# Layer norm in groups of four tiles, each followed by its projections, and head 0's values inside the first attention slot

**Trace summary.** How to read it: one execution, slowest core, us unless ns; L and a number is a source line. 1 busy time by engine, 2 the same in 40 slices (tenths; PEclk the granted TensorE clock), 3 DMA queues, 4 the chain that set the end, 5 groups by cost and what they waited for, 6 DMA issues and landing times.

```text
span 3264.0 us, 49921 instructions; the slowest of 8 cores (3251.2 to 3264.0 us)
## 1 busy us (share of the span) xinstructions
PE 2922.6 (90%) x14168; PEld 1362.7 (42%) x14168; DVE 1806.3 (55%) x3969; ACT 912.1 (28%) x1459; POOL 1547.7 (47%) x1612
## 2 busy tenths in 40 slices
PE   3889999999999998757888759899999999999987
PEld 2434444444444443224545334344444444444433
DVE  5845556555655554354565566555555556555544
ACT  2022222222222222315555021222222222222232
POOL 1155656565565645630110211555556555656464
PEclk9999999999999999877999879999999999999999
DMA  6233434453433423520110321454445454423154
GB/s 188 76 84 81 94 78 91 81 94 82 90 85 85 88 50 77 96 69 1 40 46 21 88 61 25 86 88 87 92 85 93 86 88 81 97 79 85 36 75 129
DMA packets 205161, 257.68 MB, mean 79 GB/s; under 512 B 12768, under 2 KB 132192, under 8 KB 204896
## 3 DMA queue, kind: packets, MB, share of 16 engines
q1 hardware_dynamic: 133376, 174.11, 19.6%
q10 hardware_dynamic: 71520, 80.39, 17.1%
HBM read 245.54 MB, written 8.91 MB: 78 GB/s over the span
## 4 chain that ended last, share of the span: by engine, by line
PE 69%; DVE 10%; DMA 7%; issue 7%; ACT 4%; POOL 2%; DVEq 0%; ACTq 0%; POOLq 0%; SPq 0%
PE psp L503 58%; PE psb L503 5%; PE pbb L503 5%; DMA STG<-fo 4%; DVE ARN L1049 2%; DVE VACC L1034 1%; DVE U L1088 1%; DVE SCR L942 1%; POOL SCR L461 1%; ACT ARN L817 1%; PE pbb L512 1%; DVE SCR L943 1%; POOL SC L461 1%; ACT L887 1%; DMA STG<-fv 1%
## 5 line engine op out<-in xcount | busy, mean ns | idle before, releaser
L1058 DVE SCALAR_TENSOR_TENSOR X<-psp,X 128x512 f32<-128x512 f32 x512 | 351.9, 688 | 569.1 <-PE psp L503 568.9
L857 ACT ACTIVATE CTXH<-psb 128x512 bf16<-128x512 f32 x512 | 304.6, 597 | 1011.2 <-PE psb L503 829.1
L857 ACT ACTIVATE EXPT<-psb 128x512 bf16<-128x512 f32 x512 | 305.1, 597 | 749.2 <-PE psb L503 623.0
L503 PE MATMUL psp<-WB,ARN 128*128 128x512 bf16 x1792 | 424.3, 384 | 21.4 <-DVE ARN L1049 10.8
L503 PE MATMUL psp<-WA,XN 128*128 128x512 bf16 (+1 forms) x2048 | 432.2, 364 | 5.2 <-ACT QH L887 2.8
L1034 DVE SCALAR_TENSOR_TENSOR VACC<-psp,GTM,VACC 128x128 f32<-128x128 f32 x1536 | 419.8, 341 | 2.9 <-DVE VACC L1034 2.2
L427 POOL CAST WA<-STG 128x512 bf16<-128x512 f32 x208 | 143.4, 691 | 539.9 <-PE psp L503 305.9
L1031 DVE TENSOR_SCALAR VACC<-psp,GTM 128x128 f32<-128x128 f32 x512 | 174.1, 346 | 383.5 <-PE psp L503 371.0
L503 PE MATMUL psp<-ARN 128*128 128x512 bf16 x1536 | 366.2, 382 | 18.6 <-DVE ARN L1049 11.0
L461 POOL TENSOR_TENSOR SCR<-SCR,CTXH 128x512 f32<-128x512 f32 x256 | 313.3, 1224 | 134.4 <-ACT CTXH L857 128.2
L461 POOL TENSOR_TENSOR SC<-SC,CTXH 128x512 f32<-128x512 f32 x256 | 307.6, 1202 | 116.4 <-ACT CTXH L857 107.4
(11 more groups left out here) (122 smaller groups left out, 3183.7 us busy)
## 6 DMA issues: line engine op xcount, KB each, us to landing
STG<-fv SPq DMA_DIRECT2D x256, 256.0 KB, 2.8
STG<-fo SPq DMA_DIRECT2D x256, 256.0 KB, 2.8
ARN<-gsc ACTq DMA_DIRECT2D x64, 1024.0 KB, 16.2
STG<-fq_t SPq DMA_DIRECT2D x32, 256.0 KB, 3.6
STG<-fk_t SPq DMA_DIRECT2D x32, 256.0 KB, 2.9
y<-X ACTq DMA_DIRECT2D x16, 512.0 KB, 7.5
X<-x SPq DMA_DIRECT2D x8, 512.0 KB, 17.3
X<-x ACTq DMA_DIRECT2D x8, 512.0 KB, 17.6
```

The costliest lines, as they stand in the source:

```text
L503: return pe.e.matmul(out, lhsT, rhs, start=start, stop=stop, skip_group_check=True)
L857: S.es.on(act.e.activation(ES(r), BS[r % 2], AF.Exp, scale=SCALE_FFN))
L1058: S.o_ev.on(v.scalar_tensor_tensor(x, PSB[BANK["o", n, j]], 0.5, x, ALU.mult, ALU.add))
```

**Timings so far.**

| what | us |
|---|---|
| median time of the kernel | 3286.37 |
| span of the profiled execution (slowest core; the cores lie at 3251.2 to 3264.0) | 3264.0 |
| busy: TensorE matmul / VectorE / GpSimd / ScalarE | 2922.6 / 1806.3 / 1547.7 / 912.1 |
| block 1: first statistics, first value group, first scores of slot 0 | 8.92, 110.57, about 164.5 |
| layer norm of the linear attention: first and last normalising pass on the chain | 1472.37, 1494.08 |
| block 2: first normalising pass on the chain, values begin, values end | 1892.35, about 1963, 2014.59 |
| distance of one tile's statistics from the next, VectorE | 1.70 |
| copy of a transposed tile into XN, VectorE | 0.69 |
| normalising pass of a tile, ScalarE | 1.24 |

**Task.**

```python
x = x + 0.5 * ffn(layernorm(x))      # block 1
x = x + attn(layernorm(x))           # linear attention
x = x + 0.5 * ffn(layernorm(x))      # block 2, the same weights as block 1

def ffn(x):     # T=2048, D=1024, H=8 heads, E=8 experts, 128 wide; top-2 experts per head
    gate_v, gate_o = top2(sigmoid(x @ sel_v.T)), top2(sigmoid(x @ sel_o.T))
    q, k = x @ q_w.T, x @ k_w.T
    v = sum_e gate_v[e] * (x @ v_w[h, e])
    ctx = softmax(q k^T / sqrt(128)) v
    return sum_e,h (gate_o[e] * ctx) @ o_w[h, e]

def attn(x):    # q = silu(x Wq), k = exp(k - cumlogsumexp(k)), state scan over T, RMS norm,
    ...         # times silu(x Wg1 Wg2), then Wo
```

**Patch.** Layer norm goes by groups of four tiles on all engines, with the statistics of the next group between the copies; odd tiles are copied into XN by ScalarE. Each group is followed by its gates, keys and queries; ScalarE now evicts head 0's keys and queries. The first input tiles are spread over both queues, the last eight come behind the weights of gates, keys and queries. Gates are made in halves, those of the values in the prologue and those of the outputs in slot 0. Head 0's values move from the prologue into slot 0, and head 1's from slots 0, 1 and 2 into slots 1 and 2. Scratch buffers move, so that the parts can overlap.

```diff
-def prologue_groups():
-    for g in range(4):
-        yield ("sel", g)
-        yield ("k", 0, g)
-        yield ("q", 0, g)
-    for i in range(NT):
-        yield ("v", 0, i, 0)
-        yield ("v", 0, i, 1)
-        if i in (1, 3, 5, 7):
-            yield ("gt", i // 2)
+def prologue_groups(g):
+    return [("sel", g), ("k", 0, g), ("q", 0, g)]
...
 def slot_groups(n):
     h, q4 = n // 4, n % 4
+    if n == 0:
+        placed = []
+        for i in range(NT):
+            placed += [(i, ("v", 0, i, 0)), (i, ("v", 0, i, 1))]
+            if i in (1, 3, 5, 7):
+                placed.append((i, ("og", i // 2)))
+            if i in (2, 4, 6, 8):
+                placed.append((i, ("gt", i // 2 - 1)))
+        return placed
     ahead, close = [], []
     if h + 1 < H:
-        if q4 < 3:
+        if n in (1, 2):
+            ahead = [("v", 1, i, eg) for i in range(8 * n - 8, 8 * n) for eg in range(2)]
+        elif q4 < 3:
...
 sp_program:
-            for i in range(0, NT, 2):
+            def load_x(i):
                 S.x_in[i].on(sp.e.dma_start(X[:, i * D:(i + 1) * D], ...))
+            load_x(1)
+            load_x(3)
             for p in range(len(P.all)):
+                if p == P.last(("qk", 0, 0)):
+                    for i in range(8, NT):
+                        load_x(i)
...
 pool_program, before block 2:
                     cast(("qk", 1, 0))
+                    gp.wait_ge(S.oc_ps, NU * 2)
+                    gp.wait_ge(S.spb, NU * 4)
+                    cast(("fsel", 1))
                     gp.wait_ge(S.wo_ps, 32)
-                    cast(("fsel", 1))
...
 pe_program:
             def ffn(f):
-                for g in prologue_groups():
-                    group(f, g)
+                for k in range(4):
+                    layernorm(2 * f, k)
+                    for g in prologue_groups(k):
+                        group(f, g)
                 scores(f, 0)
                 scores(f, 1)
...
             def gla():
+                layernorm(1, 0)
                 for g in range(4):
-                    pe.wait_ge(S.ln_xn, NT + 4 * g + 4)
+                    if g < 3:
+                        layernorm(1, g + 1)
...
 act_program:
+            def layernorm(ln, g):
+                ...            # Ln and Exp on four columns
+                normalize_tile(ln, i0)
+                normalize_tile(ln, i0 + 1)
+                place_tile(ln, i0 + 1)
+                normalize_tile(ln, i0 + 2)
+                normalize_tile(ln, i0 + 3)
+                place_tile(ln, i0 + 3)
+            def prologue(f, g):
+                ...            # sigmoid of both halves, then
+                for wi in (1, 0):
+                    act.wait_ge(S.qk_ps, f * H * 8 + 2 * g + 2 - wi)
+                    S.qk0_ev.on(act.e.copy((QH, KH)[wi][:, g * 512:(g + 1) * 512],
+                                           PSB[BANK["qk"[wi], 0, g]]))
             def ffn(f):
-                for g in range(4):
-                    sigmoid(f, g)
+                layernorm(2 * f, 0)
+                layernorm(2 * f, 1)
+                prologue(f, 0)
+                layernorm(2 * f, 2)
+                prologue(f, 1)
+                layernorm(2 * f, 3)
+                prologue(f, 2)
+                prologue(f, 3)
...
-                        if t2 == 8:
+                        if n == 0 and t2 in (3, 5, 7, 9):
+                            store_gates(f, (t2 - 3) // 2)
+                        if t2 == (8 if n else 12):
                             spread_gates(f, n)
...
+            for i in (0, 2, 4, 5, 6, 7):
                 S.x_in[i].on(act.e.dma_start(X[:, i * D:(i + 1) * D], ...))
...
 dve_program:
+            def layernorm(ln):
+                for i in range(4):
+                    statistics(ln, i)
+                variance(ln, 0)
+                shift(ln, 0)
+                for g in range(4):
+                    for k in range(4):
+                        if g < 3:
+                            statistics(ln, 4 * g + 4 + k)
+                        if k < 2:
+                            place_tile(ln, 4 * g + 2 * k)
+                    if g < 3:
+                        variance(ln, g + 1)
+                    if g > 0 and ln != 1:
+                        gates(ln // 2, g - 1, 0)
+                    if g < 3:
+                        shift(ln, g + 1)
+                if ln != 1:
+                    gates(ln // 2, 3, 0)
```

More of the change, by code:

```diff
@@ L70 @@
 )
-DMA_SIGNALS = ("const_in", "stg0", "stg1", "gsc0", "gsc1", "gbc", "y_out")
+DMA_SIGNALS = ("ident_in", "const_in", "stg0", "stg1", "gsc0", "gsc1", "gbc", "y_out")
 class Pieces:
@@ L161, in bank_numbers @@
     banks = {}
-    for group in (list(prologue_groups()) + [g for n in range(NSL) for _, g in slot_groups(n)]
+    for group in ([g for k in range(4) for g in prologue_groups(k)] + [g for n in range(NSL) for _, g in slot_groups(n)]
                   + list(final_groups())):
-        if group[0] != "ctx":
+        if group[0] not in ("ctx", "og"):
             banks[group] = len(banks) % 4
@@ L300, in slot_loads @@
             return out
+        FSEL = GFMH
         contents = {"wg1": columns(din["wg1_t"], 0, 1024, QKW, 0),
@@ L387, in build_program @@
         UB = U1[:, :].bitcast(BF16)
-        GSCR = ARN[:, 0:4096].bitcast(F32)
+        LNT = VH
+        EXPF = EXPT[:, :].bitcast(F32)
+        CTXF = CTXH[:, :].bitcast(F32)
+        VSCR = (EXPF[:, 0:256], EXPF[:, 256:512], CTXF[:, 0:256])
+        OSCR = tuple(ARN[:, k * 512:(k + 1) * 512].bitcast(F32) for k in range(3))
         GCTX = ARN[:, 0:4096]
@@ L400, in VHB, with QK0 @@
             return VH[:, :] if h % 2 == 0 else UB[:, 0:2048]
+        def QK0(f, wi, g):
+            return f * 8 + 2 * g + 1 - wi
         def QKN(f, h, wi, g):
-            return FH(f, h) * 8 + (2 * g + 1 - wi if h == 0 else (1 - wi) * 4 + g)
+            return (f * (H - 1) + h - 1) * 8 + (1 - wi) * 4 + g
         def SL(f, n):
@@ L457, in add_exponentials @@
                     gp.wait_ge(S.dn_ps, SL(f, n) - 1)
+                    if n == 1:
+                        gp.wait_ge(S.ogate, f * 4 + 4)
                     S.den.on(gp.e.tensor_tensor(acc, ES(r - 1), ES(r), ALU.add))
@@ L503, in mm @@
                 return pe.e.matmul(out, lhsT, rhs, start=start, stop=stop, skip_group_check=True)
[L505 to L508, removed]
+            def layernorm(ln, g):
+                pe.wait_ge(S.ident_in, 1)
+                for i in range(4 * g, 4 * g + 4):
                     pe.wait_ge(S.ln_xst, ln * NT + i + 1)
@@ L520, in select_gates @@
                 pe.wait_ge(S.cast, P.last(("fsel", f)))
-                pe.wait_ge(S.ln_xn, 2 * f * NT + 4 * g + 4)
+                pe.wait_ge(S.ln_xn0, 2 * f * 8 + 2 * g + 2)
+                pe.wait_ge(S.ln_xn1, 2 * f * 8 + 2 * g + 2)
                 pe.wait_bank(freed, b)
@@ L555, in gate_transposes @@
                 b = BANK["gt", g]
-                pe.wait_ge(S.gate, (f * 4 + g) * 2 + 2)
+                pe.wait_ge(S.ogate, f * 4 + g + 1)
                 pe.wait_bank(freed, b)
@@ L566, in denominators @@
                 b = BANK["den", n]
+                pe.wait_ge(S.const_in, 5)
                 pe.wait_ge(S.den, SL(f, n) * 15 + 15)
@@ L601, in scores @@
                 h, q4 = n // 4, n % 4
-                pe.wait_ge(S.qk_ev, QKN(f, h, 1, t2 // 4) + 1)
-                pe.wait_ge(S.qk_ev, QKN(f, h, 0, q4) + 1)
+                if h == 0:
+                    pe.wait_ge(S.qk0_ev, QK0(f, 1, t2 // 4) + 1)
+                    pe.wait_ge(S.qk0_ev, QK0(f, 0, q4) + 1)
+                else:
+                    pe.wait_ge(S.qk_ev, QKN(f, h, 1, t2 // 4) + 1)
+                    pe.wait_ge(S.qk_ev, QKN(f, h, 0, q4) + 1)
                 pe.wait_bank(freed, 4 + r % 2)
@@ L802, in act_program @@
             act = Engine(e)
[L804 to L819, removed]
@@ L821, in sigmoid, with normalize_tile @@
-            def sigmoid(f, g):
-                act.wait_ge(S.sel_ps, f * 4 + g + 1)
-                act.wait_ge(S.gate, (f * 4 + g) * 2)
-                S.sig.on(act.e.activation(GSCR[:, 0:512], PSB[BANK["sel", g]], AF.Sigmoid))
+            def normalize_tile(ln, i):
+                act.wait_ge(S.ln_nmr, ln * 4 + i // 4 + 1)
+                act.wait_ge(S.ln_tp, ln * NT + i - 1)
+                S.ln_xst.on(act.e.activation(LNT[:, (i % 2) * D:(i % 2 + 1) * D], X[:, i * D:(i + 1) * D],
+                                             AF.Identity, bias=LNS[:, 32 + i:33 + i],
+                                             scale=LNS[:, 48 + i:49 + i]))
@@ new lines, in place_tile, with layernorm @@
+            def place_tile(ln, i):
+                act.wait_ge(S.ln_tp, ln * NT + i + 1)
+                dst = XN.ap().rearrange("p (c t) -> p c t", c=ND)[:, :, i * 128:(i + 1) * 128]
+                S.ln_xn1.on(act.e.copy(dst, PBB[1].ap().rearrange("p (c q) -> p c q", c=ND)))
+            def layernorm(ln, g):
+                i0 = 4 * g
+                rstd = LNS[:, 48 + i0:52 + i0]
```

(101 more changed lines are left out.)

59 lines of the change are left out of this document (27 added, 32 removed).

**Outcome.** The kernel now needs 1.6% more time.

The changed kernel takes 3348.76 us (median of 6 runs) where the kernel before takes 3285.86 (6 runs in turns with it): ratio 1.0161, 95% interval 1.0113 to 1.021. Measured once more, in a later session, it was 3348.45 against 3268.4 us, ratio 1.0247 (1.02 to 1.0293). So it is slower, by 1.6 to 2.5%: some 63 us in the first measurement. The forecast was 3292 us, next to no change, with a range up to 3330. The medians hold a few runs in which one die ran at a lower clock; the ratios leave them out.

A forecast was written before the change was run, and what follows sets the result against it. Prologues were taken as bound by VectorE, ScalarE and hand-offs, the slots by TensorE. First block -28 + 33 + 13 = +18, last -26 + 33 = +7, layer norm between -19: +6 us, so 3292 us, range 3262 to 3330.

The forecast's parts named there:

- Prologue, 28 and 26 us gained: Prologues of both expert-attention blocks: groups of 15 to 17 us let slot 0 begin near 82 us; 28 and 26 us gained.
- TensorE waits near 3 us a step for VectorE's passes over the tile's own values, a step takes 6.9 us: Slot 0: in-order TensorE waits for seven VectorE passes and an add, near 3 us; a step is 3.45 + 0.45 + 3.0.
- With the output gates slot 0 takes 114 us, 15.5 more than values and slot 0 before: Slot 0: sixteen steps take 110 us, 114 with output gates, against 98.5 us before; 15.5 us lost a block.
- the 98.5 us before: Kernel before the change: values plus slot 0, counted as 54 + 44.5 us, the base of the 15.5 us loss.
- GpSimd's early casts hold block 1 up by 13 us: First block: early casts still end near 128 us, and the exponential of step 4 waits some 13 us more.
- The DMA stall of slot 0, 18.93 us, hides behind the longer slot: Slot 0: the existing 18.93 us load stall is covered by the longer slot.
- Slots 1 and 2 lose 17 us: Slots 1 and 2 hold all 32 value groups of head 1, ten more than before: 17 us lost a block.
- The layer norm between block 1 and the linear attention gains 19 us: Between the first two blocks: with groups of four, twelve of sixteen statistics leave the way; 19 us gained.
- The strongest rival: Slot 0: TensorE idle nearly half, clock falls to 1.2 GHz, 3410 us; chance of slower by over 2%: 0.07.

**Why the prediction was wrong.**

The main cause of the slower time is where the values were put. With all value groups placed as before and the rest of the change kept, the kernel took 0.9992 (0.9976 to 1.0008) of the time before; the change took 1.0161 and, in a second measurement, 1.0247. Two things make up most of it. In slot 0 the context matmul stands behind the value groups of the tile that it reads, and TensorE waits 2.56 us a step for VectorE: one tile ahead, with the same work, the gated context of slot 0 came 26 us earlier in block 1 and 32 us in block 2, and the ratio fell to 1.0083. In slots 1 and 2 ten more groups stand: slots 1 to 3 took 142.4 us for 118. The forecast had both things in its sum, as losses of 15.5 and 17 us a block; the first turned out at 33 to 36 us. That is the step that failed most. The gains to set against them were put too high as well: 28 and 26 us for the prologues, which gave 18 to 20 up to slot 0's first exponential, and 19 us for the layer norm between, which gave 2.

Point by point:

- *Prologue, 28 and 26 us gained.* Too high, for a wait that the forecast did not have. TensorE reached slot 0's first scores at 84.2 us (82 forecast), but then stood 9.5 us in block 1 and 7.9 us in block 2: ScalarE's first exponential waits for the value gates of the last two groups, two chains of some 6 us on VectorE that follow the last sigmoids and lie in the exponentials' buffers. VectorE gated its first values at 97.6 us, before at 111.2. The measure before was too late as well: at 110.6 us TensorE made its third value group, the first stood at 104.3. With the values back behind the prologue they fill this wait on TensorE, and VectorE began them 19 us earlier than before in block 1 (92.2 us) and 18 us earlier in block 2. A group took 17 to 18 us in block 1 (15 to 17 forecast); in the linear attention, whose groups have no gates, it took 12.2. No run moved the scratch or these gates, so what that would give back is open.
- *TensorE waits near 3 us a step for VectorE's passes over the tile's own values, a step takes 6.9 us.* Right: 2.56 us and 6.60 us in plain steps.
- *With the output gates slot 0 takes 114 us, 15.5 more than values and slot 0 before.* Here the sum failed most. The gated context came 139 us after the start of this work (92.3 us), where values and slot 0 had needed 103 to 106: 33 to 36 us lost. Three parts of the miss can be read. First, slot 0 took 123 us from there to its last context matmul, not 114. The gates were put at 1 us each; the steps around them took mostly 7.9 to 10.3 us, partly because the clock fell: 16 value matmuls took 4.66 to 5.82 us where they take 3.62 at full clock. Without the selection of the output gates the gated context came only 7 to 8 us earlier, so the fallen clock is not theirs alone. Second, the 98.5 us before were counted up to 209.2 us, but slot 0's last context matmul stood at 204.3: 94 us. Third, the gated context followed the last context matmul by 15.9 us where it took 12.0 before; this belongs to the denser slot 1, since with ten groups of head 1 back in slot 0 it took 12.1.
- *GpSimd's early casts hold block 1 up by 13 us.* Wrong. The last early cast ended at 115.2 us, not at 128: the first weights no longer come behind eight input tiles on their queue (first cast at 12.18 us, 33.08 before). This error had the other sign and hid a part of the others.
- *The DMA stall of slot 0, 18.93 us, hides behind the longer slot.* Right: from 100 us on GpSimd waited at most 2.4 us for a load in block 1's slot 0 (slowest core).
- *Slots 1 and 2 lose 17 us.* The moved work was right, 17.3 us. What was missing: TensorE waits 4.08 us for slot 0's gated context, and 16 matmuls behind the wait take 6.3 us where they take 3.62: 24 us.
- *The layer norm between block 1 and the linear attention gains 19 us, since twelve statistics leave the way to the first normalised tile.* It gained 2. The first normalised tile did come 21 us earlier (7.8 us after the first statistics, 29.0 before), but the groups then followed 12.2 us apart, so that the last tile was normalised at 49.8 us (52.0 before). VectorE's copy of the third tile stands between the statistics of the next group and waits 2.4 us for its transposes, so two statistics, the variance and the Ln/Exp round all come after it; with two shorter waits VectorE stands 4.3 of each 12.2 us. This is read from the order in the trace, no run changed it. From the first statistics to the first Silu after it took 68.4 us, before 69.5:

```profile
1488.05 0.69 DVE L1020 COPY XN<-pbb 128x1024 bf16<-128x1024 bf16 x1 [2.43 <-PE pbb L533]
1488.66 0.68 DVE L997 BATCH_NORM_STATS2 SCR<-X 128x6 f32<-128x512 f32 x1
...
1491.91 0.17 DVE L1007 TENSOR_SCALAR LNS<-LNS 128x4 f32<-128x4 f32 x1
```

- *The strongest rival, slot 0 at 1.2 GHz throughout, 3410 us.* It did not come: the granted clock of slot 0 was 0.90 to 0.91. Waits of 2.56 us left it up in most steps; it fell after the longer waits around the gates, and for a part of some plain steps too (two of fifteen in the run without the selection of the output gates: 8.1 us for 6.6). The Trainium skill, page "TensorE: Matmul & The Clock Gate", Part 1, tells of a gate that sets TensorE's clock to half or to full speed by how busy the engine has been recently. The times of the same eight matmuls here (1.89 or 3.57 us), and of sixteen (3.62 us, or 4.7 to 5.8 with a part of them slow), agree.

By stages the misses add up. In block 1 the gated context of slot 0 was forecast 0.5 us later than before and came 14.6 us later; in block 2 it was forecast 10.5 us earlier and came 12.9 us later. Slots 1 to 3 lost 6.5 and 7.4 us more than forecast, and the layer norm between gave 17 us less. Together that is 68 us on top of the 5 to 6 us forecast.

Why does the gain of 18 to 19 us in each prologue not show once the values are back? The output gates are four times 5.5 us of VectorE. Before, they were made in the prologue; in halves, they land where TensorE waits for VectorE. Among the values they stretch these from 54 to 72 us. In slot 0 they hold TensorE before their transposes (7.62 us at the first), the load behind the gate broadcast is waited for 11.2 us after them, and slot 0 takes some 24 us longer; the ratios are 0.9992 and 1.0017. That the gates are what eats the gain is read from these two traces: no run had the values back and the output gates left out. What stays open besides: whether a place exists in which they cost nothing (later than slot 0's middle, with the gate broadcast later too), and how much of the difference between 1.0161 and 1.0247 is due to the last head of block 1, whose four slots took between 120 and 150 us on different cores and runs without a change to them.

**What to carry to other kernels.**

When work moves from a stage of its own into a pipelined stage, look at its distance to its first use in the order of the engine that does both: a result that another engine must finish in between needs at least one step of distance, or each step becomes the sum of both engines' times (6.60 us here, and 3.88 one tile ahead). Before counting a shorter stage as a gain, follow the work that was taken out of it to where it lands; if the busy engine there is the one that the others wait for, the gain is paid back in full. Look at the scratch of the work that moves, too: gates made in the exponentials' buffers held the first exponential, and with it TensorE, for 8 to 9.5 us. And in a group pipeline write down the order on each engine: with a copy that waits between two statistics, 2 us came of the 19 that were forecast.

**What the runs showed of the hardware.**

- A chain of 14 VectorE operations, most of them dependent, on 32 or 256 f32 elements a partition takes 5.5 us when nothing else is in its way: an operation on 256 elements lasts 0.42 us and the dependent next one starts 0.53 us after it, on 32 elements 0.19 and 0.30. With 512 and 64 elements such a chain took 7.7 to 8.9 us, so half the elements did not take half the time.
- Idle gaps of 2.56 us in every 6.60 left TensorE at full clock in most steps (16 matmuls in 3.62 us), but not in all: in two of the fifteen steps of a slot without the output gates' selection, 16 matmuls behind such a gap took some 4.7 us. After a gap of 4.08 us the next 16 took 6.3 us, and after 7.62 us the next 8 took 2.91 us instead of 1.89.
- Beside a 1 MB broadcast of gates (15.0 us to landing) a 256 KB load of the other queue took 13.8 us, where such loads have a median of 3.6 us in the kernel before; that the one held the other up is read from their times.
